# Vector-engine order in two expert pairs, the gate softmax in PSUM, and a reordered opening of a signature, attention and expert kernel

## The diff under test

Opening: the six raw weight tiles have a buffer each, three of them in space that later holds expert weights, and all their loads are issued at the start; the bias is loaded behind them under a semaphore of its own. VectorE prepares the increments of the first two steps, then those of the other 61 after its splits and its second factor. Its order becomes factor, first tile, low parts of the first step, other tiles. TensorE begins the first product once the first low part is there.

Groups: VectorE's order in a pair was product, steps, low part. In pair 16 (the steps of v) it becomes steps, low part, product; in the pair of the steps of comb, low part, steps, product. The steps from pe_out on move two pairs earlier, so that comb goes from pair 27 to pair 25. The gate's differences, exponentials and masked weights stay in the PSUM bank of the gate scores. The six slots of x3 that are taken three pairs apart move from the end of a group to its beginning.

```diff
 PK = C1 + 5 * C
-RAW = 3
+FIRST = 2
+HALF = 3
 X, Y = KT, KT + 1
...
         ident = sb("ident", [P, P])
+        s0 = ExitStack()
+        ws_more = sb("ws_more", [P, HALF, NU], F32, s0)
+        s0.close()
         w_hi = sb("w_hi", [P, WCOLS], F32R)
...
+        def raw_tile(k):
+            n = ORDER.index(k)
+            return ws_raw[:, n, :] if n < HALF else ws_more[:, n - HALF, :]
         def after(eng, s, value):
...
-            sp.dma_start(h_sb[:, RING - 1, :], bias.to_broadcast([P, D])).then_inc(s_in, 16)
             w4 = wt[C + C * C + C ** 3:, :].rearrange("(k p l) o -> k p (l o)", k=KT, l=C)
...
             def load_tile(k):
-                raw, landed = ws_raw[:, ORDER.index(k) % RAW, :], s_raw[ORDER.index(k) % RAW]
+                raw, landed = raw_tile(k), s_raw[k]
                 if k < KT:
...
-            load_tile(0)
-            load_tile(1)
-            load_tile(Y)
-            sp.wait_ge(s_rawlo, N_LO[0])
-            load_tile(2)
-            sp.wait_ge(s_rawlo, N_LO[1])
-            load_tile(3)
+            for k in ORDER:
+                load_tile(k)
+            sp.dma_start(h_sb[:, RING - 1, :], bias.to_broadcast([P, D])).then_inc(s_bias, 16)
             sp.wait_ge(s_rawlo, N_LO[Y])
-            load_tile(X)
             sp.dma_start(ws_xy[BC + C1_STEP:BC + C1_STEP + C1, 1, :].bitcast(F32),
...
                 s = slot[:, j, :]
+                if isinstance(t, int) and t in (0, FIRST):
+                    pool.wait_ge(s_pre, N_PRE // 2 if t < FIRST else N_PRE)
                 after(pool, s_acc, (t - RING + 1) * C if not isinstance(t, int) or t >= RING else 0)
...
             def split_tile(k):
-                n = ORDER.index(k)
-                act.wait_ge(s_raw[n % RAW], {0: 16, 1: 16, Y: 64, 2: 32, 3: 32, X: 96}[k])
+                act.wait_ge(s_raw[k], {X: 32, Y: 64}.get(k, 16))
                 o = ws_hi[:, k, :] if k < KT else ws_xy[:, k - KT, :]
-                nc.scalar.activation(o, ws_raw[:, n % RAW, :], ACT.Copy).then_inc(s_rawhi, 1)
+                nc.scalar.activation(o, raw_tile(k), ACT.Copy).then_inc(s_rawhi, 1)
...
-            for k in ORDER[:3]:
+            for k in ORDER[:2]:
                 split_tile(k)
             high_parts(0, 0)
-            for k in ORDER[3:]:
+            for k in ORDER[2:]:
                 split_tile(k)
...
                 high_parts(t % RING, t)
+            act.wait_ge(s_rawlo, N_LO[3])
             split_chunk(0)
...
                     act.wait_ge(s_dv, g * N_DV + DV["gsub"])
-                    nc.scalar.activation(ex[0:TT], ex[0:TT], ACT.Exp).then_inc(s_ac, 1)
+                    nc.scalar.activation(pa[0:TT, PT * NE:2 * PT * NE], pa[0:TT, 0:PT * NE], ACT.Exp).then_inc(s_ac, 1)
                 if name == "combT":
...
-            def vec(k):
-                return steps[:, :, k:k + C]
-            nc.vector.memset(ws_raw[BC:P, ORDER.index(Y) % RAW, :], 0.0).then_inc(s_clear, 1)
+            nc.vector.memset(raw_tile(Y)[BC:P], 0.0).then_inc(s_clear, 1)
...
-            dve.wait_ge(s_in, 48)
-            setup(nc.vector.tensor_tensor(vec(K_V)[:, :, 1:C], x_sb[:, 1:, :], x_sb[:, 0:T, :], ALU.subtract), False)
-            setup(nc.vector.tensor_tensor(vec(K_V)[:, :, 0], t_sb[:, 1:], t_sb[:, 0:T], ALU.subtract), False)
-            setup(nc.vector.tensor_tensor(s1_sb[:, :, 1:C], x_sb[:, 0:T, :],
-                                          x_sb[:, 0:1, :].to_broadcast([P, T, C - 1]), ALU.subtract), False)
-            setup(nc.vector.tensor_scalar(s1_sb[:, :, 0], t_sb[:, 0:T], t_sb[:, 0:1], None, ALU.subtract), False)
-            setup(nc.vector.memset(steps[:, :, K_ONE], 1.0))
-            setup(nc.vector.tensor_scalar(vec(K_VH), vec(K_V), 0.5, None, ALU.mult), False)
-            setup(nc.vector.tensor_scalar(vec(K_VT), vec(K_V), 1.0 / 3.0, None, ALU.mult), False)
-            setup(nc.vector.scalar_tensor_tensor(vec(K_E1), vec(K_V), 0.25, s1_sb[:], ALU.mult, ALU.add), False)
-            setup(nc.vector.scalar_tensor_tensor(vec(K_D1), vec(K_V), 1.0 / 3.0, s1_sb[:], ALU.mult, ALU.add), False)
-            setup(nc.vector.scalar_tensor_tensor(vec(K_C), vec(K_V), 0.5, s1_sb[:], ALU.mult, ALU.add))
-            assert pre[0] == N_PRE
+            dve.wait_ge(s_in, 32)
+            def prepare(a, b):
+                def vec(k):
+                    return steps[:, a:b, k:k + C]
+                base = s1_sb[:, a:b, :]
+                setup(nc.vector.tensor_tensor(vec(K_V)[:, :, 1:C], x_sb[:, a + 1:b + 1, :], x_sb[:, a:b, :],
+                                              ALU.subtract), False)
+                setup(nc.vector.tensor_tensor(vec(K_V)[:, :, 0], t_sb[:, a + 1:b + 1], t_sb[:, a:b], ALU.subtract), False)
+                setup(nc.vector.tensor_tensor(base[:, :, 1:C], x_sb[:, a:b, :],
+                                              x_sb[:, 0:1, :].to_broadcast([P, b - a, C - 1]), ALU.subtract), False)
+                setup(nc.vector.tensor_scalar(base[:, :, 0], t_sb[:, a:b], t_sb[:, 0:1], None, ALU.subtract), False)
+                setup(nc.vector.memset(steps[:, a:b, K_ONE], 1.0))
+                setup(nc.vector.tensor_scalar(vec(K_VH), vec(K_V), 0.5, None, ALU.mult), False)
+                setup(nc.vector.tensor_scalar(vec(K_VT), vec(K_V), 1.0 / 3.0, None, ALU.mult), False)
+                setup(nc.vector.scalar_tensor_tensor(vec(K_E1), vec(K_V), 0.25, base, ALU.mult, ALU.add), False)
+                setup(nc.vector.scalar_tensor_tensor(vec(K_D1), vec(K_V), 1.0 / 3.0, base, ALU.mult, ALU.add), False)
+                setup(nc.vector.scalar_tensor_tensor(vec(K_C), vec(K_V), 0.5, base, ALU.mult, ALU.add))
+            prepare(0, FIRST)
...
-                raw = ws_raw[:, n % RAW, :]
+                raw = raw_tile(k)
...
+            factor(0, 0)
             split_tile(0)
-            factor(0, 0)
-            split_tile(1)
-            split_tile(Y)
             low_parts(0, 0)
-            split_tile(2)
-            split_tile(3)
+            for k in ORDER[1:-1]:
+                split_tile(k)
             factor(1, 1)
+            prepare(FIRST, T)
+            assert pre[0] == N_PRE
             dve.wait_ge(s_move, 16)
+            dve.wait_ge(s_bias, 16)
...
                        ALU.subtract, ALU.mult).then_inc(s_dv, 1)
+            logit, weight = (pa[0:TT, k * PT * NE:(k + 1) * PT * NE].rearrange("p (a e) -> p a e", a=PT) for k in range(2))
...
                     nc.vector.memset(top[0:TT, :, TOPK:8], SENTINEL).then_inc(s_dv, 1)
-                    nc.vector.tensor_tensor(ex[0:TT], score[0:TT, :, 0:NE],
-                                            top[0:TT, :, 0:1].to_broadcast([TT, PT, NE]),
+                    nc.vector.tensor_tensor(logit, logit, top[0:TT, :, 0:1].to_broadcast([TT, PT, NE]),
                                             ALU.subtract).then_inc(s_dv, 1)
...
                     k = DV["comb"]
-                    nc.vector.tensor_tensor(mask[0:TT], mask[0:TT], ex[0:TT], ALU.mult).then_inc(s_dv, 1)
+                    nc.vector.tensor_tensor(logit, mask[0:TT], weight, ALU.mult).then_inc(s_dv, 1)
                     dve.wait_ge(s_dv, base + k - 3)
-                    nc.vector.tensor_reduce(gsum[0:TT], mask[0:TT], AX_X, ALU.add).then_inc(s_dv, 1)
+                    nc.vector.tensor_reduce(gsum[0:TT], logit, AX_X, ALU.add).then_inc(s_dv, 1)
                     dve.wait_ge(s_dv, base + k - 2)
...
                     dve.wait_ge(s_dv, base + k - 1)
-                    nc.vector.tensor_tensor(comb[0:TT], mask[0:TT], grs[0:TT].unsqueeze(2).to_broadcast([TT, PT, NE]),
+                    nc.vector.tensor_tensor(comb[0:TT], logit, grs[0:TT].unsqueeze(2).to_broadcast([TT, PT, NE]),
                                             ALU.mult).then_inc(s_dv, 1)
...
                 for q in qs:
-                    hidden(g, q)
-                    if attention:
-                        for name in NAMES:
-                            if q == RUN[name]:
-                                dve_step(g + 1, name)
-                    if q >= LO_LAG:
-                        low_part(g, q - LO_LAG)
-                    elif prev:
-                        low_part(g - 1, NQ - LO_LAG + q)
+                    for part in AHEAD.get(q, ORDERED) if attention else ORDERED:
+                        if part == "product":
+                            hidden(g, q)
+                        elif part == "low" and (q >= LO_LAG or prev):
+                            low_part(g if q >= LO_LAG else g - 1, (q - LO_LAG) % NQ)
+                        elif part == "steps" and attention:
+                            for name in NAMES:
+                                if q == RUN[name]:
+                                    dve_step(g + 1, name)
                     if attention and q == NQ - 2:
...
             transposes(0, 0)
-            pe.wait_ge(s_atlo, 3)
+            pe.wait_ge(s_atlo, 1)
             for k in range(KT + 2):
+                if k == KT:
+                    pe.wait_ge(s_atlo, 3)
```

(22 more changed lines are left out.)

## The computation

```python
h = tok(x)                       # signature levels 1..4 of each prefix (63 steps), @ W.T + b
h = h + attn(layernorm(h))       # scores = q k^T, softmax over axis 1, @ v
x = layernorm(h)
scores = x @ w_gate.T
top_vals, top_idx = top_k(scores, 6)
comb[token, top_idx] = softmax(top_vals)
x1 = silu(einsum('td,eid->tei', x, w1)); x3 = einsum('td,eid->tei', x, w3)
y = einsum('tei,eid->ted', x1 * x3, w2)
h = h + einsum('ted,te->td', y, comb) + (silu(x @ w_sg.T) * (x @ w_su.T)) @ w_sd.T
```

## Baseline

| what | value |
|---|---|
| device time, median of 3 runs | 1796.17 us (1795.3 to 1796.34) |
| profiled execution: its time / its span | 1796.19 us / 1794.4 us |
| TensorE (PE) busy, share of the span | 1716.7 us, 96% |
| VectorE (DVE) busy | 1324.5 us, 74% |
| ScalarE (ACT) busy | 841.2 us, 47% |
| GpSimd (POOL) busy | 981.5 us, 55% |
| mean granted TensorE clock, of full speed | 0.991 |

### Profiler output for the unedited kernel

How to read it: one execution, slowest core, us unless ns; L and a number is a source line. 1 busy time by engine, 2 the same in 40 slices (tenths; PEclk the granted TensorE clock), 3 DMA queues, 4 the chain that set the end, 5 groups by cost and what they waited for, 6 DMA issues and landing times.

```text
span 1794.4 us, 30454 instructions
## 1 busy us (share of the span) xinstructions
PE 1716.7 (96%) x7912; PEld 1400.7 (78%) x7912; DVE 1324.5 (74%) x2983; ACT 841.2 (47%) x1475; POOL 981.5 (55%) x1108
## 2 busy tenths in 40 slices
PE   5999999999989999999999999999999999999998
PEld 4888888888767878787877878787777878787787
DVE  7888888888557676777777686777767677777765
ACT  2111111111045655555656655556656656555654
POOL 5666666655135555555555555555555545455555
PEclk9999999999999999999999999999999999999999
DMA  3001101000044545454544545454544554454453
GB/s 93 28 27 32 33 27 29 27 9 11 13 102 99 124 105 117 101 127 101 121 101 101 121 112 114 97 127 104 117 104 97 121 122 105 102 119 112 104 119 81
DMA packets 104360, 157.16 MB, mean 88 GB/s; under 512 B 11180, under 2 KB 101548, under 8 KB 104336
## 3 DMA queue, kind: packets, MB, share of 16 engines
q1 hardware_dynamic: 104336, 156.87, 37.4%
HBM read 146.49 MB, written 10.32 MB: 87 GB/s over the span
## 4 chain that ended last, share of the span: by engine, by line
PE 63%; issue 18%; DVE 11%; POOL 5%; DMA 1%; ACT 1%; DVEq 0%; POOLq 0%; SPq 0%; ACTq 0%
PE u_ps L940 6%; PE u_ps L942 6%; PE u_ps L941 6%; POOL scaled L489 5%; PE x_ps L1079 4%; PE x_ps L1073 4%; PE x_ps L1083 4%; PE y_ps L1115 4%; PE x_ps L1074 4%; PE y_ps L1113 4%; PE y_ps L1112 4%; PE x_ps L1087 4%; PE x_ps L1080 4%; PE u_ps L962 3%; DVE hid_lo L896 2%
## 5 line engine op out<-in xcount | busy, mean ns | idle before, releaser
L489 POOL TENSOR_TENSOR scaled<-sig,cbb 128x504 f32<-128x504 f32 x512 | 657.3, 1287 | 594.6 <-ACT sig L612 444.6
L891 DVE TENSOR_TENSOR x_ps<-x_ps,scaled 128x504 f32<-128x504 f32 x512 | 351.3, 686 | 338.2 <-POOL scaled L489 335.3
L612 ACT ACTIVATE sig<-x_ps 128x504 f32<-128x504 f32 x544 | 322.1, 592 | 271.8 <-PE x_ps L1083 221.8
L618 ACT ACTIVATE hid_hi<-x_ps 128x504 fp32r<-128x504 f32 x544 | 321.9, 592 | 231.5 <-DVE x_ps L891 211.1
L896 DVE TENSOR_TENSOR hid_lo<-x_ps,hid_hi 128x504 fp32r<-128x504 f32 x544 | 364.3, 670 | 0.6
L1079 PE MATMUL x_ps<-x_hi,w_hi 128*128 128x504 f32 x544 | 219.2, 403 | 48.2 <-DVE hid_lo L896 48.1
L1073 PE MATMUL x_ps<-x_hi,w_hi 128*128 128x504 f32 x544 | 232.2, 427 | 0.0
L1083 PE MATMUL x_ps<-x_lo,w_hi 128*128 128x504 f32 x544 | 215.2, 396 | 0.0
L1074 PE MATMUL x_ps<-x_hi,w_lo 128*128 128x504 f32 x544 | 214.3, 394 | 0.0
L1113 PE MATMUL y_ps<-hid_hi,w_lo 128*128 128x504 f32 x544 | 214.0, 393 | 0.0
L1115 PE MATMUL y_ps<-hid_lo,w_hi 128*128 128x504 f32 x544 | 213.8, 393 | 0.2 <-DVE hid_lo L896 0.2
(11 more groups left out here) (128 smaller groups left out, 2488.4 us busy)
## 6 DMA issues: line engine op xcount, KB each, us to landing
cbb<-routing_weights SPq DMA_DIRECT2D x254, 504.0 KB, 6.4
chunk<-ffw SPq DMA_DIRECT2D x16, 408.0 KB, 3.2
h_tokens<-h_sb SPq DMA_DIRECT2D x63, 64.0 KB, 1.5
out<-y_sb SPq DMA_DIRECT2D x32, 126.0 KB
h_tok<-h_tokens SPq DMA_DIRECT2D x30, 126.0 KB
ws_raw<-wt SPq DMA_DIRECT2D x4, 512.0 KB, 4.9
routing_weights<-combT SPq DMA_DIRECT2D x32, 63.0 KB, 2.1
cbb<-routing_weights SPq DMA_DIRECT2D x8, 126.0 KB, 2.9
```

What stands on the lines that cost most here:

```text
L489: nc.gpsimd.tensor_tensor(scaled[:, q % 2, :], sig[:, q % 2, :], cbb[:, k % 2, (q - 2) % BATCH, :], ALU.mult).then_inc(s_sc, 1)
L612: nc.scalar.activation(sig[:, q % 2, :], x1_ps[:, q % 2, 0:GT], ACT.Silu).then_inc(s_silu, 1)
L618: nc.scalar.activation(hid_hi[:, k, :], x3_ps[:, X3_SLOT[q], 0:GT], ACT.Copy).then_inc(s_hi, 1)
L891: nc.vector.tensor_tensor(hid, hid, factor, ALU.mult).then_inc(s_h, 1)
```

## Measured

The edit saved 3.4% of the run time.

The changed kernel takes 1734.47 us (median; 1732.33 to 1736.33) against 1795.89 us: ratio 0.9658, 95% interval 0.9641 to 0.9675.

A forecast was written before the change was run, and what follows sets the result against it. The prediction took TensorE to bound the groups. From 1796.2 us it subtracted 42 us for the groups' waits and 2 us for the opening, giving 1752 us, range 1745 to 1767.

The forecast's parts named there:

- Which waits go: In each group, VectorE's new orders end TensorE's waits in pair 16 (0.88 us) and comb's pair (2.08 us).
- So 2.6 to 2.96 us come out of each of the 15 groups: Groups with attention: saving from the two waits for low parts, 39 to 44 us over all 15.
- The residue of 0 to 0.4 us a group: Part of the two waits in pair 16 and comb's pair expected to remain, 0 to 0.4 us a group.
- The move of the slots and of the steps keeps the distances between steps: Groups: moving x3 slots and steps by two pairs leaves step distances unchanged; no separate gain was counted.
- The opening: Before the groups: first product some 5 us earlier, then waits for later tiles; gain 1 to 3 us, 2 in the sum.
- The other side: Comb's pair: late product delays following pairs, TensorE waits over 3 us a group, about 1800 us; slower given chance 0.03.

## Afterwards

### Why the prediction was right in its direction and too small in its size

The main cause: TensorE bounds the groups of experts, and the change takes away its two recurring waits for VectorE's low part (0.88 and 2.08 us listed in a group), and with them stretches at half clock. A group with attention takes 76.15 us instead of a mean of 80.45 us. Over 14 of them that is 60.2 us of the 61.4 measured.

- **Which waits go.** The prediction said that the low part comes late in pair 16, behind the steps of v, and in comb's pair, behind product and comb, and that the new orders end both waits. That holds for the change as a whole: of 48.1 us of waits of x3 for low parts, 7.3 us are left, all in the first group. The orders need the rest of the scheduling, though. With the old order in the changed kernel the time is 1822.02 us, as TensorE then waits 3.03 us a group for v. With both orders put alone into the kernel before it is 1765.08 us, as a wait of 1.7 us a group stays, at the next place where an x3 slot is only three pairs old.
- **What a wait is worth: the step that failed.** "So 2.6 to 2.96 us come out of each of the 15 groups" took the listed idle times as the price; measured are 4.30 us a group. First, the listed idle runs from the modelled end of the last product. By starts, pair 16 loses 1.05 us and comb's pair 2.24 us, and each restart 0.10 us more: 3.5 us, not 2.96. Secondly, in 8 of 14 groups of the kernel before TensorE ran at half clock behind comb's wait (0.42 us between starts instead of 0.23), which made the group 81.0 instead of 79.6 us. Nine extra products put into that wait, which did not shorten it, kept the clock up in all 14 groups, which then took 79.6 us each, and took 11.9 us off the kernel (1782.98 us). So 0.84 us a group were clock, and 3.5 + 0.84 = 4.3.
- **The residue of 0 to 0.4 us a group.** There is none at the two places; a group's first product starts 0.26 us late (0.13 us before). The prediction gave comb's steps no shorter time. They took 2.8 us in the kernel before, 2.0 us with the new orders and the earlier steps but the softmax still in SBUF, and 1.5 us in PSUM, with the new order and with the old one. The first and the last of the four steps, in the kernel before and then with orders and earlier steps alone:

```profile
656.52 0.89 DVE L865 TENSOR_TENSOR mask<-mask,ex 126x256 f32<-126x256 f32 x1
658.11 1.21 DVE L871 TENSOR_TENSOR comb<-mask,grs 126x256 f32<-126x256 f32 x1
```

```profile
647.14 0.54 DVE L865 TENSOR_TENSOR mask<-mask,ex 126x256 f32<-126x256 f32 x1
648.38 0.73 DVE L871 TENSOR_TENSOR comb<-mask,grs 126x256 f32<-126x256 f32 x1
```

  What PSUM changes shows best in the subtraction of the gate's maximum:

```profile
650.46 1.29 POOL L489 TENSOR_TENSOR scaled<-sig,cbb 128x504 f32<-128x504 f32 x1 [1.19 <-ACT sig L612]
650.57 1.47 DVE L850 TENSOR_TENSOR ex<-score,top 126x256 f32<-126x256 f32 x1
```

  That is the kernel before, starts and durations: VectorE's operation with two operands in SBUF ends behind the GpSimd operation that it meets. In the changed kernel one operand is in PSUM, and beside the same GpSimd operation it takes 0.42 us:

```profile
643.71 1.29 POOL L493 TENSOR_TENSOR scaled<-sig,cbb 128x504 f32<-128x504 f32 x1 [1.22 <-ACT sig L616]
643.79 0.42 DVE L863 TENSOR_TENSOR pa<-pa,top 126x256 f32<-126x256 f32 x1
```

  The Trainium skill, in "SBUF — State Buffer", section "Who interferes with whom", says that a VectorE instruction with two SBUF inputs contends with a GpSimd instruction that reads SBUF, and that one with at most one SBUF input, outside the two-port modes, does not. The trace agrees: 1.47 against 0.42 us, and in the first group, where no such GpSimd operation ran, the old form took 0.41 us.
- **"The move of the slots and of the steps keeps the distances between steps"** gave these two no share. They have one. The late product in comb's pair delays the low parts of the pairs behind it, and pair 31 took an x3 slot only three pairs old. Moving the steps from pe_out on two pairs earlier took the kernel with both orders from 1765.08 to 1751.73 us. Putting the old slots back into the changed kernel cost 9.8 us on balance (1744.29 us): 1.0 us more in each of 14 groups, less what the first group gets back.
- **The opening.** Forecast were 1 to 3 us, 2 in the sum; TensorE reached its first product after the signature steps 1.2 us earlier (472.44 against 473.65). Over all profiled kernels that start lies at 473.60 to 474.01 us with the old opening and at 472.44 to 473.48 us with the new, so the size is uncertain. The way there was as forecast, with other sizes: TensorE's first product with a weight tile started 9.0 us earlier (11.91 against 20.88) instead of some 5, TensorE then waited for later tiles, and the third step's transposes started 2.7 us earlier (29.67 against 32.35), behind a wait of 2.10 us. Not forecast was the half clock behind that wait (a granted clock of 0.50 from 31 to 34 us): it left 1.0 us of the lead by the next transposes (38.39 against 39.43). Nor was the first group: there the moved slots make TensorE wait 7.27 us for the first low part. Against the same kernel with the old slots the group loses 4.1 us, counted from the first product after the signature steps.
- **The other side.** A late product that stalls TensorE over 3 us at new places did not come about, but its mechanism is real: with both orders put alone into the kernel before, the wait moved to pair 31, at 1.72 us.

The gain by steps, each from a kernel run: pair 16's order 29.2 us, comb's order 0.6, the earlier steps 13.3, softmax in PSUM and new opening together 7.4, the moved slots 9.8. The shares hold for this sequence only, as the parts depend on each other. The softmax was not run alone; with it and the opening the groups went from 77.49 to 77.16 us, 4.6 us over 14 of them, and as the opening lies ahead of the groups, these are put down to the softmax.

### What to carry to other kernels

Price a wait of TensorE by the distance between starts, compared with the usual one, not by the listed idle, and look at the spacing of the products behind it: half clock there is part of the price. Where groups of the same work take two different times, look for that first. When an operation is put behind others to free an earlier one, follow what hangs on it to the next place where buffers lie closest together, and move that place away.

### What the runs showed of the hardware

- One wait did not decide alone whether half clock followed it. In the kernel before, comb's wait of 2.1 us was followed by half clock in 8 of 14 groups. With only pair 16's wait (0.88 us, ending 27 us earlier) taken away, the same 2.1 us were followed by it in none. With both orders alone, a wait of 1.7 us was followed by it in 2 of 14 groups; with the old order in the changed kernel, one of 3.03 us in all 14. Why is not shown: taking pair 16's wait away also shortened every group to 78.4 us, so the earlier wait itself and the changed times of the later one are not told apart.
- The Trainium skill, in "TensorE: Matmul & The Clock Gate", section "HAM oscillation — how this bites in real kernels", tells of a kernel in which a wait recurring with every tile brought the clock down each time. The trace of the kernel before agrees that a recurring wait can do that, with a granted clock of 0.50 from 741 to 743 us, behind the wait that ended at 739.58, but there it did so in 8 of 14 groups only.
